# Gradient stage: silu outputs transposed by DMA instead of TensorE, the second layer moved to the end of a pair

## What was changed

The silu outputs of tiles 4 to 63 are no longer transposed by TensorE. ScalarE splits each float32 of `hf` into its two 16-bit words (`split_words`), one transposing DMA moves the 128 x 2048 words, ScalarE joins them and rounds the high half (`join_words`), and GpSimd subtracts the low half (`rest_moved`). The low half of h itself goes from GpSimd to VectorE for these tiles. `predict` comes last in a turn and waits for its operands half by half; its residual, `round_dT`, `rest_dT` and the residual's transposes come at the start of the next turn. The buffers of h's halves go from four to two, the PSUM banks of the first layer from three to four. GpSimd's sum of an odd tile waits until VectorE has made the low half of the next residual.

```diff
-ZBANKS = 3
+ZBANKS = 4
+def by_dma(g):
+    return 4 <= g < 2 * NPAIR
...
-        hh = [sb(f"h_h{i}", [P, HID], F32R) for i in range(4)]
-        hl = [sb(f"h_l{i}", [P, HID], F32R) for i in range(4)]
+        hh = [sb(f"h_h{i}", [P, HID], F32R) for i in range(2)]
+        hl = [sb(f"h_l{i}", [P, HID], F32R) for i in range(2)]
+        hT_f = [sb(f"hT_full{i}", [P, HID]) for i in range(2)]
+        wordsT = [sb(f"h_wordsT{i}", [P, 2 * HC, P], U16) for i in range(2)]
...
 # TensorE, predict(p)
-                pe.wait_ge(*hT_low.at(2 * p + blocks_of(p) - 1, 1))
                 for m in range(KC):
+                    for half in range(2):
+                        ks = range(4 * half, 4 * half + 4)
+                        for b in range(blocks_of(p)):
+                            g = 2 * p + b
+                            pe.wait_ge(*(moved_low[b].at(g, half) if by_dma(g) else hT_low.at(g, half)))
...
 # TensorE, order of a turn (p >= 2)
+                    forward(p, 0)
+                    transpose_d(p - 1)
+                    forward(p, 1)
+                backward(p - 1, 0)
+                backward(p - 1, 1)
+                accumulate_w2(p - 1, 0)
+                if not by_dma(g):
                     transpose_h(p, 0)
+                accumulate_w2(p - 1, 1)
+                if p < NPAIR and not by_dma(g + 1):
                     transpose_h(p, 1)
+                accumulate_w2(p - 1, 2)
+                accumulate_w2(p - 1, 3)
+                if p < NPAIR:
+                    for t in range(4):
+                        accumulate_w1(p - 1, t)
+                    predict(p)
...
 # ScalarE
+            def split_words(g):
+                b = g % 2
+                act.wait_ge(*h_half.at(g, 1))
+                act.wait_ge(*moved_low[b].at(g - 2, 1))
+                e.activation(hT_f[b][:].bitcast(U16).rearrange("p (s n) -> p s n", s=2),
+                             hf[b][:].bitcast(U16).rearrange("p (n s) -> p s n", s=2), ACTF.Copy).then_inc(*words_made[b](g))
+            def join_words(g):
+                b = g % 2
+                act.wait_ge(*words_moved[b].at(g))
+                e.activation(hT_f[b][:].bitcast(U16).rearrange("p (n s) -> p s n", s=2),
+                             wordsT[b][:].rearrange("p (s k) t -> p s (k t)", s=2), ACTF.Copy).then_inc(*words_joined[b](g))
+                act.wait_ge(*words_joined[b].at(g))
+                act.wait_ge(*pred_done.at(g // 2 - 1))
+                for half, hc in enumerate(cols):
+                    ks = slice(4 * half, 4 * half + 4)
+                    e.activation(hTh[:, ks, block[b]], hT_f[b][:, hc].rearrange("p (k t) -> p k t", k=4), ACTF.Copy).then_inc(*moved_high[b](g, half))
+            for p in range(2, PAIRS):
+                g = 2 * p
+                round_dT(p - 1)
+                forward(p, 0)
+                round_dp(p - 1)
+                    split_words(g)
+                    forward(p, 1)
+                    seeds(g)
+                        split_words(g + 1)
+                backward(p - 1, 0)
+                    seeds(g + 1)
+                backward(p - 1, 1)
+                        join_words(g + b)          # b = 0, 1
+                    round_h(p, b)                  # b = 0, 1
+                round_xn(p)
+                    round_xT(p + 1)
...
 # VectorE, turn p
+                    residual(p - 1)
+                    rest_dT(p - 1)
                     forward(p, 0)
+                    rest_dp(p - 1)
+                    forward(p, 1)
                 backward(p - 1, 0)
                 backward(p - 1, 1)
                 # add_w2 x4, add_w1 x4
+                        rest_xn(p)
+                    rest_xT(p + 1)
+                        rest_h(g)
+                        rest_h(g + 1)
...
 # GpSimd
+                if g % 2 and 3 <= g < TILES - 2:
+                    pool.wait_ge(*dT_low.at((g + 1) // 2))      # in sum_dz(g)
+            for p in range(2, PAIRS):
+                g = 2 * p
+                sum_dz(g - 3)
+                slope(g)
+                    slope(g + 1)
+                rest_dz(g - 2)
+                rest_dz(g - 1)
+                sum_dz(g - 2)
+                        rest_moved(g + b)          # b = 0, 1; two halves each
...
 # SyncE
+            def move_words(g):
+                b = g % 2
+                sp_.wait_ge(*words_made[b].at(g))
+                sp_.wait_ge(*words_joined[b].at(g - 2))
+                e.dma_start(wordsT[b][:], hT_f[b][:].bitcast(U16), transpose=True).then_inc(*words_moved[b](g))
```

More of the change, by code:

```diff
@@ L10 @@
 I32 = mybir.dt.int32
+U16 = mybir.dt.uint16
 ACTF = mybir.ActivationFunctionType
@@ L849 @@
 TILES = 2 * NPAIR + 1
-ZBANKS = 3
+ZBANKS = 4
+def by_dma(g):
+    return 4 <= g < 2 * NPAIR
 def gradient_banks():
-    out = [("z", g, i) for g in range(4) for i in range(2)]
-    for p in range(PAIRS + 1):
-        now, both, old = p < PAIRS, p < NPAIR, p >= 1
+    z = [("z", g, i) for g in range(TILES) for i in range(2)]
+    out = [("hT", g, i) for g in range(2) for i in range(2)] + [("pred", 0), ("dT", 0)]
+    for p in range(1, PAIRS):
         g = 2 * p
[L859 to L871, removed]
+        out += [("dT", p - 1)] if p >= 2 else []
+        out += [("dh", g - 2 + b, i) for b in range(2) for i in range(2)]
+        out += [("g2", p - 1, 0)]
+        out += [("hT", g, i) for i in range(2) if not by_dma(g)]
+        out += [("g2", p - 1, 1)]
+        out += [("hT", g + 1, i) for i in range(2) if p < NPAIR and not by_dma(g + 1)]
+        out += [("g2", p - 1, t) for t in (2, 3)]
+        g1 = [("g1", p - 1, t) for t in range(4)]
+        out += g1 + [("pred", p)] if p < NPAIR else [("pred", p)] + g1[:2] + [("dT", p)] + g1[2:]
+    out += [("dh", TILES - 1, i) for i in range(2)] + [(k, NPAIR, t) for k in ("g2", "g1") for t in range(4)]
     out.append(("sums",))
-    return [u for u in out if u[0] == "z"], [u for u in out if u[0] != "z"]
+    return z, out
 def chunk_blocks(C):
@@ L978, in gradient_phase @@
         h_half, rest_made = signal("h_half", kinds["z"]), signal("rest_made", kinds["z"])
+        moved_tiles = [[g for g in tiles if by_dma(g) and g % 2 == b] for b in range(2)]
+        words_made, words_joined = ([signal(f"{n}{b}", moved_tiles[b]) for b in range(2)] for n in ("words_made", "words_joined"))
+        words_moved = [signal(f"words_moved{b}", moved_tiles[b], 16) for b in range(2)]
+        moved_high, moved_low = ([signal(f"{n}{b}", [(g, half) for g in moved_tiles[b] for half in range(2)]) for b in range(2)]
+                                 for n in ("moved_high", "moved_low"))
         hT_low, dz_half = signal("hT_low", kinds["hT"]), signal("dz_half", kinds["dh"])
@@ L988, in gradient_phase @@
         sig_half, seeded = signal("sig_half", kinds["z"]), signal("seeded", kinds["z"])
+        h_low_v = signal("h_low_v", [g for g in tiles if by_dma(g)])
         h_high, dz_high = signal("h_high", tiles), signal("dz_high", tiles[:-1])
@@ L996, in gradient_phase @@
         zeroed = signal("zeroed", ("g1", "dz", "g2"))
-        slope_made, h_low, dz_summed = (signal(n, tiles) for n in ("slope_made", "h_low", "dz_summed"))
+        slope_made, dz_summed = (signal(n, tiles) for n in ("slope_made", "dz_summed"))
+        h_low = signal("h_low", [g for g in tiles if not by_dma(g)])
         dz_low = signal("dz_low", tiles[:-1])
@@ L1013, in freed, with h_taken, h_rest @@
                     "g2": g2_added, "g1": g1_added}[kind].at(*key)
+        def h_taken(g):
+            return words_made[g % 2].at(g) if by_dma(g) else hT_done.at(g, 1)
+        def h_rest(g):
+            return h_low_v.at(g) if by_dma(g) else h_low.at(g)
         def xT_ready(p):
@@ L1049, in predict @@
                     mc = slice(m * P, (m + 1) * P)
-                    i = matmul_split(e, acc[:, m * 2 * P:m * 2 * P + N], [(w2Th[:, k, mc], w2Tl[:, k, mc]) for k in range(HC)],
-                                     [(hTh[:, k, 0:N], hTl[:, k, 0:N]) for k in range(HC)])
+                    for half in range(2):
[3 more added lines that the diff above has]
+                            pe.wait_ge(*(moved_low[b].at(g, half) if by_dma(g) else hT_low.at(g, half)))
+                        i = matmul_split(e, acc[:, m * 2 * P:m * 2 * P + N], [(w2Th[:, k, mc], w2Tl[:, k, mc]) for k in ks],
+                                         [(hTh[:, k, 0:N], hTl[:, k, 0:N]) for k in ks], first=half == 0, last=half == 1)
                 i.then_inc(*pred_done(p))
@@ L1074, in accumulate_w2 @@
                 pe.wait_ge(*dp_low.at(p))
-                pe.wait_ge(*h_low.at(2 * p + n - 1))
+                pe.wait_ge(*h_rest(2 * p + n - 1))
                 pe.wait_ge(*freed("g2", p, t))
@@ L1078, in accumulate_w2 @@
                     hc = slice((2 * t + u) * P, (2 * t + u + 1) * P)
-                    i = matmul_split(e, acc[:, u * D:(u + 1) * D], [(hh[(2 * p + b) % 4][:, hc], hl[(2 * p + b) % 4][:, hc]) for b in range(n)],
```

(242 more changed lines are left out.)

## The computation

```python
# x (8, 1024, 256); k_flat, v_flat: 8 x (64 + 1024) rows of 256; hidden width 1024
x_in = concat([mem, layernorm(x)])            # per sequence
out_swa = sliding_window_attention(x_in)      # window 128
loss = 0.5 * sum((silu(k_flat @ w1.T + b1) @ w2.T + b2 - v_flat) ** 2)
grads = grad(loss)((w1, b1, w2, b2))          # the stage that changes
upd = (1 - alpha) * p - theta * grads         # for each parameter
out_mem = mlp(upd, k_flat)
x = x + (g1 * out_swa + g2 * out_mem)         # two sigmoid gates
x = x + mixture_of_experts(layernorm(x))      # top 2 of 8, fixed capacity
```

## Baseline

| | before |
|---|---|
| median of 3 runs | 2488.6 us (2484.82 to 2489.92) |
| profiled execution, its own time | 2488.06 us |
| its span | 2486.2 us |
| mean granted TensorE clock | 0.987 |
| TensorE busy | 2409.8 us, 97% |
| VectorE busy | 1763.4 us, 71% |
| GpSimd busy | 1404.7 us, 56% |
| ScalarE busy | 1289.9 us, 52% |

### Profiler output for the unedited kernel

The page is one execution under the profiler, slowest core; times in us unless marked ns, Lnnn a source line. Parts: engine busy times, 40 slices in busy tenths (PEclk is TensorE's granted clock), DMA queues, the critical chain, the costliest instruction groups (busy, mean ns, idle before and its releaser), DMA issues. The chain is left out here.

```text
span 2486.2 us, 41156 instructions
## 1 busy us (share of the span) xinstructions
PE 2409.8 (97%) x15649; PEld 2156.5 (87%) x15649; DVE 1763.4 (71%) x3700; ACT 1289.9 (52%) x2270; POOL 1404.7 (56%) x940
## 2 busy tenths in 40 slices
PE   7999999799999999999999989999999879999998
PEld 6888888688888888888888878888888769999998
DVE  7777776577766667677766676777777657777666
ACT  4778888544444444444444446666666433433333
POOL 3565657566666666666666644666666553333333
PEclk9999999899999999999999999999999889999999
DMA  3222222600000001000000132333222134434441
GB/s 124 88 77 86 86 76 74 250 26 26 26 26 26 26 28 34 26 26 31 26 26 22 45 96 79 100 99 98 91 75 72 37 130 141 145 131 150 141 135 58
DMA packets 135284, 190.33 MB, mean 77 GB/s; under 512 B 13426, under 2 KB 103959, under 8 KB 134960
## 3 DMA queue, kind: packets, MB, share of 16 engines
q1 hardware_dynamic: 121264, 157.27, 19.3%
q0 software_dynamic: 13824, 30.44, 3.6%
HBM read 123.13 MB, written 72.12 MB: 79 GB/s over the span
## 5 line engine op out<-in xcount | busy, mean ns | idle before, releaser
L2192 POOL TENSOR_TENSOR m_hl<-m_hf,m_hh 128x512 fp32r<-128x512 f32 x112 | 158.5, 1421 | 111.2 <-ACT m_hh L1841 109.8
L2553 POOL DMA_INDIRECT out<-e_ys,slot_token x80 | 83.0, 1037 | 231.7 <-DVE e_ys L2509 219.1
L104 PE MATMUL e_ps_y<-r_w_h,e_hl 128*128 128x256 f32 x640 | 181.1, 283 | 0.0
L104 PE MATMUL e_ps_y<-r_w_l,e_hh 128*128 128x256 f32 x640 | 179.0, 280 | 0.0
L104 PE MATMUL e_ps_y<-r_w_h,e_hh 128*128 128x256 f32 x640 | 178.9, 280 | 0.0
L839 POOL DMA_INDIRECT xbuf_d<-xn,scatter_rows x128 | 152.6, 1192 | 46.5 <-issue 38.1
L2442 ACT ACTIVATE e_hf<-e_ps_z,e_b 128x640 f32<-128x640 f32 x128 | 101.8, 795 | 147.1 <-PE e_ps_z L104 146.6
L700 POOL TENSOR_TENSOR prob<-prob,softmax_small 128x1024 f32<-128x1024 f32 x65 | 123.1, 1894 | 71.7 <-DVE softmax_small L633 71.7
L104 PE MATMUL e_ps_z<-slotsT_h,w_l 128*128 128x320 f32 x512 | 159.0, 310 | 1.3 <-DVE slotsT_l L2487 1.3
L1190 ACT ACTIVATE dpredT_h<-dpredT 128x512 fp32r<-128x512 f32 (+1 forms) x33 | 20.6, 626 | 267.3 <-DVE dpredT L1314 262.3
L104 PE MATMUL e_ps_z<-slotsT_l,w_h 128*128 128x320 f32 x512 | 158.9, 310 | 0.0
(11 more groups left out here) (313 smaller groups left out, 9071.0 us busy)
## 6 DMA issues: line engine op xcount, KB each, us to landing
shared_x<-in_x SPq DMA_DIRECT2D x32, 512.0 KB, 5.0
shared_xT<-xT_d SPq DMA_DIRECT2D x64, 256.0 KB, 4.7
new_w1T<-in_W SPq DMA_DIRECT2D x16, 1024.0 KB
new_w2T<-in_W SPq DMA_DIRECT2D x16, 1024.0 KB, 5.8
xbuf_d<-new_w1T SPq DMA_DIRECT2D x16, 650.0 KB, 9.0
slots<-xbuf_d SPq DMA_DIRECT2D x15, 650.0 KB, 6.8
xn_d<-xn SPq DMA_DIRECT2D x32, 256.0 KB, 2.5
xT_d<-shared_xT SPq DMA_DIRECT2D x32, 256.0 KB, 2.6
```

Source lines behind the costliest of these rows:

```text
L104: i = e.matmul(out, a, b, start=first and not onto and n == 0, stop=last and n == len(terms) - 1, skip_group_check=onto)
L2192: e.tensor_tensor(hl[:, t, 0:N], hf[(HC * C + t) % NZ][:, 0:N], hh[:, t, 0:N], ALU.subtract).then_inc(*h_low(C, t))
L2553: e.indirect_dma_start(io["out"], bass.IndirectOffsetOnAxis(ap=token[i % 2][:, b:b + 1], axis=0), ys[:, b], None, bounds_check=NT - 1, oob ...
```

## A guess before measuring

The prediction took TensorE to bound the stage that the change acts on. Removing 480 transposes saves 62 us, less some 35 us of new waits: 27 us less, 2462 us, range 2432 to 2540 us.

## Measured

The edit saved 1.5% of the run time.

| | before | after |
|---|---|---|
| median | 2489.07 us (4 runs) | 2450.94 us (2450.47 to 2451.43, 4 runs) |
| ratio | | 0.9849, 95% interval 0.9838 to 0.9861 |
| profiled execution, its own time | 2488.06 us | 2450.69 us |
| its span | 2486.2 us | 2448.9 us |
| one pair of tiles | 30.21 us | 28.82 us |

The kernel is 38 us faster. Over 30 pairs the 1.39 us come to 42; about 4 are given back once, at the start, where the first two second layers lie 31.9 us apart in place of 27.7.

What follows compares the result with a forecast made beforehand.

Steps and rivals of the forecast that it cites:

- TensorE bounds the stage: First layer's gradient: TensorE was busy for 400.00 of 400 us, a pair every 30.0 us, so shortening its list shortens the kernel.
- The transposes are worth 62 us, 2.1 a pair: TensorE's list: removing 480 transposes of silu outputs, 0.129 us each, saves 62 us, 2.1 us of every pair.
- TensorE waits 1 to 1.5 us a pair for GpSimd's halves, 35 us in all: Before the second layer: operands come at about 24 us, TensorE arrives at about 22.6, costing 1 to 1.5 us a pair.
- The sum: Whole kernel: 62 us saved minus some 35 us of waits is 27 us less, 2462 us.
- VectorE's swap can collide with GpSimd, but late in the pair, where it is not awaited: Low halves of h, moved to VectorE: a subtraction beside GpSimd took 2.74 us; a collision late in the pair isn't awaited.
- The other side: a transfer of 8 us or more, which would make 2590 us: Transposing DMA: at 8 us or more TensorE stands 5 us per pair, about 2590 us; chance of any slower result 0.35.
- ScalarE has room: 2.1 us per copy of half words: ScalarE, per tile: two added copies of 2048 half words, 2.1 us each, 8.4 us a pair, still fit.

## Review

### Why the prediction was right, and which of its terms were not

The main cause is what the prediction named: TensorE was the limit of the gradient stage, and 480 transposes left its list. With the whole new order but the transposes back on TensorE the kernel took 2488.5 us, as before. The change took 38 us off (2489.1 to 2450.9): 1.39 us from each of 30 pairs, 30.21 to 28.82, less about 4 us that the new order costs once in its first pair.

- *TensorE bounds the stage.* Right: it was busy for 400.00 of 400 us before, and 520 more transposes in the kernel before made it 52.5 us longer. By the starts of its matmuls a pair is 30.21 us, not the 30.0 that the prediction counted.
- *The transposes are worth 62 us, 2.1 a pair.* This term was too large. It multiplied the busy time of their row, 0.129 us each, which counts the overlap with the matmuls on either side. Doubling them in the kernel before cost 52.5 us for 520, 0.101 each, and 1.75 us a pair, 0.109 for each of its 16. The starts of the matmuls before and behind eight of them lie 0.88 us further apart than without them, 0.11 each. With every wait of TensorE removed the new kernel's pair is 28.41 us, 1.80 below the old one. So the term is 48 to 54 us.
- *TensorE waits 1 to 1.5 us a pair for GpSimd's halves, 35 us in all.* Right place, wrong size: 0.40 us, 12 us in all. The forecast had TensorE arrive 22.6 us into the pair and its operands come at about 24; in the trace, counted from the pair's first matmul, it was ready at 22.8, the operands came at 23.0, and it began at 23.2. The estimate of 12.7 us for the end of the second tile's slope, for which the prediction names no row, was 0.6 too late (12.1). GpSimd's subtractions of dz took 2.42 us in place of the 2.65 they had taken before; the subtractions of the halves followed each other every 1.26 us, not 1.2.
- *The sum.* The forecast was 27 us less and the measured change 38. The two errors lie in opposite directions: 62 - 35 gave 27, and 52 - 12 is 40. That the total came within 11 us is in part luck: the wait alone was put 23 us too high.
- *VectorE's swap can collide with GpSimd, but late in the pair, where it is not awaited.* This step failed in its second half, though the kernel doesn't suffer from it. The change holds GpSimd's sum back until the residual's low half is made, and with that hold alone taken out the kernel took 2473.9 us, 23 more. One of VectorE's subtractions of 512 elements at the end of the turn then took 2.9 to 3.57 us beside GpSimd against 0.69 alone, and the residual started 1.1 us on average (up to 1.31) behind the next pair's first matmul in place of 0.20; the pair became 0.86 us longer. So the end of VectorE's turn is awaited, through the next pair's slopes and GpSimd's list. The Trainium skill says the same of the two engines: "GPSIMD Engine Reference", section Specifications, has GpSimd's SBUF interfaces shared with VectorE, with contention where a VectorE instruction has two SBUF inputs. This trace agrees: these subtractions have two, while the additions with one operand in PSUM stayed at 0.69 us beside GpSimd.
- *The other side: a transfer of 8 us or more, which would make 2590 us.* It took 4.3 us from issue to landing in the median and 6.2 at most, and every join on ScalarE began at least 0.39 us after the landing, so it never set the pace. The Trainium skill's "Advanced Engine Details and Errata", section X-Bar Transpose (TRN2), expects 350 to 400 GB/s. This trace has less: 524,288 bytes in 4.3 us are 122 GB/s, issue and latency in it, and while the packets of one transfer moved (899.4 to 901.7 us) the core's DMA engines moved some 215 GB/s.
- *ScalarE has room: 2.1 us per copy of half words.* The split took 1.91, the join 2.56, 8.9 us a pair against 8.4 forecast; ScalarE is busy for 294 of 400 us, and TensorE waits for it nowhere.

What is left of the wait belongs to a loop, not to one engine: from VectorE's residual through the slopes and GpSimd's list to the next second layer. With GpSimd's even sum moved behind the halves that TensorE awaits, the kernel took 2449.7 us, nothing gained beyond about 1 us: the low half of the input rows (`xn_l`), at the end of VectorE's turn, then met that sum, took 2.60 us and made the residual start 0.6 us later. With `xn_l` also moved into a pause of VectorE the kernel took 2439.0 us, with TensorE busy throughout; with `xn_l` moved alone, 2450.5.

### What to carry to other kernels

Price an instruction that is to be taken off a saturated TensorE by the starts of its neighbours, with and without it between them, not by the busy time of its row: here that gave 0.11 us where the row gave 0.129 and doubling the instructions 0.101 to 0.109. Where several engines hand a loop round each turn, follow the moved wait one turn on: a shorter list of one engine pays only if what it now runs beside doesn't delay the start of the next turn. Two engines that slow each other down can be kept apart by holding back the one with time to spare; here that hold was worth 23 us, more than half of the gain of the whole change.

### What the runs showed of the hardware

VectorE's subtraction of two SBUF tiles, 512 elements, took 0.69 us alone, 1.17 when it began near the end of a GpSimd instruction, 2.60 when it began 0.4 us into a sum of 2.42, and 3.57 where two GpSimd instructions followed each other. In all these cases between 600 and 1300 us, and in those of the kernel before, it ended 0.55 us after the end of a GpSimd instruction: it waited for that instruction rather than ran slower beside it. A transposing transfer of 128 x 2048 half words kept the issuing queue for 1.3 to 3.2 us (median 1.9) and landed 4.3 us after the start of its issue. ScalarE copied 2048 half words in 1.91 us when it split words (every second one read) and in 2.56 when it joined them (every second place written).
